# An iterated feed-forward over 25 chunks on one core: a new order of the passes, and the later parts' own rows scaled by GpSimd and added in PSUM

**Profile.** The page is one execution under the profiler, slowest core; times in us unless marked ns, Lnnn a source line. Parts: engine busy times, 40 slices in busy tenths (PEclk is TensorE's granted clock), DMA queues, the critical chain, the costliest instruction groups (busy, mean ns, idle before and its releaser), DMA issues.

```text
span 3807.1 us, 42139 instructions
## 1 busy us (share of the span) xinstructions
PE 1542.5 (41%) x7470; PEld 1310.1 (34%) x7470; DVE 3081.4 (81%) x7292; ACT 2453.4 (64%) x3821; POOL 2987.5 (78%) x2856
## 2 busy tenths in 40 slices
PE   2400000000000000000000059999998999999988
PEld 2300000000000000000000048877876788888866
DVE  7477777877777878777877858989998988888877
ACT  4344444444444444444444557899999999999976
POOL 6777777777777777777777659988887889999876
PEclk8755555555555555555555569999999999999999
DMA  7366666666666666666666620266667777787766
GB/s 202 130 201 219 215 213 212 220 220 220 219 215 213 213 218 212 225 215 213 214 219 219 229 86 13 56 164 157 165 162 177 182 189 194 194 193 194 178 163 157
DMA packets 631730, 713.59 MB, mean 187 GB/s; under 512 B 499785, under 2 KB 501866, under 8 KB 615269
## 3 DMA queue, kind: packets, MB, share of 16 engines
q1 hardware_dynamic: 546180, 480.32, 42.4%
q0 software_dynamic: 83824, 230.16, 20.6%
q10 hardware_dynamic: 1536, 1.18, 0.2%
HBM read 249.79 MB, written 349.24 MB: 157 GB/s over the span
## 4 chain that ended last, share of the span: by engine, by line
POOL 40%; PE 21%; issue 19%; DMA 7%; ACT 6%; DVE 4%; SPq 0%; ACTq 0%; DVEq 0%; POOLq 0%
POOL G L737 36%; PE ps L1682 18%; DMA G<-haug,idx 3%; DMA h2T<-turned 3%; POOL h L1286 3%; ACT hs L1381 2%; PE ps L1668 2%; ACT h L1369 1%; ACT th L1392 1%; DVE cst L1582 1%; DVE Hs L1600 1%; POOL rs L1293 1%; PE psum L1016 1%; ACT own L1338 1%; DVE cmv L1591 1%
## 5 line engine op out<-in xcount | busy, mean ns | idle before, releaser
L737 POOL DMA_INDIRECT G<-haug,idx x1612 | 1524.4, 946 | 497.5 <-issue 482.8
L1682 PE MATMUL ps<-WT,h2T 128*128 128x256 f32 x5880 | 1348.1, 383 | 64.1 <-DMA h2T<-turned 61.7
L1682 PEld LDWEIGHTS ps<-WT,h2T 128*128 128x128 f32 x5880 | 1096.9, 191 | 226.4 <-DMA h2T<-turned 84.6
L1286 POOL TENSOR_TENSOR h<-Hs,th 128x512 f32<-128x512 f32 x750 | 941.0, 1265 | 188.5 <-ACT th L1392 179.5
L973 DVE TENSOR_TENSOR_SCAN RS<-keep,psum 128x845 f32<-128x845 f32 x496 | 940.2, 1898 | 0.2
L1058 PE MATMUL psum<-AD,ones 128*128 128x512 f32 x2 | 2.1, 1142 | 2052.5 <-DVE AD L1075 2052.5
L1600 DVE SCALAR_TENSOR_TENSOR Hs<-ps,rs,b 128x256 f32<-128x256 f32 x1470 | 675.4, 460 | 153.8 <-PE ps L1682 136.2
L644 ACT ACTIVATE G<-RS 128x845 f32<-128x845 f32 x496 | 782.2, 1723 | 26.6 <-DVE RS L973 25.5
L636 ACT ACTIVATE decay<-el,ZC 128x4 f32<-128x4 f32 x124 | 37.1, 299 | 1045.1 <-DVE el L943 1045.1
L1058 PEld LDWEIGHTS psum<-AD,ones 128*128 128x128 f32 x2 | 0.5, 310 | 2052.8 <-DVE AD L1075 2052.8
L1582 DVE BATCH_NORM_STATS2 cst<-h 128x6 f32<-128x256 f32 x1470 | 547.7, 413 | 51.9 <-ACT h L1369 49.7
(11 more groups left out here) (161 smaller groups left out, 1175.5 us busy)
## 6 DMA issues: line engine op xcount, KB each, us to landing
sums<-G SPq DMA_DIRECT2D x124, 1716.0 KB, 6.6
turned<-hs SPq DMA_DIRECT2D x432, 256.0 KB, 2.4
G<-haug,idx POOLq DMA_INDIRECT x1612, 2.8
h2T<-turned SPq DMA_TRANSPOSE x432, 3.3
haug<-G SPq DMA_DIRECT2D x7, 924.0 KB, 3.7
X<-x SPq DMA_DIRECT2D x7, 784.0 KB, 21.6
own<-haug SPq DMA_DIRECT2D x5, 924.0 KB, 4.8
adz<-G SPq DMA_DIRECT2D x4, 830.5 KB, 32.3
```

Source lines behind the costliest of these rows:

```text
L737: pool.indirect_dma_start(out=G[:, u, t, :], out_offset=None, in_=haug[:, :], in_offset=bass.IndirectOffsetOnAxis(ap=idx[:, i % 2, u * T + ...
L1286: g.tensor_tensor(h1[:, q.t, 0:n], chunk_rows(Hs, q.j, q.w), th[:, q.t, 0:n], ALU.add).then_inc(s_add, 1)
L1682: last = nc.tensor.matmul(ps_g[q.u][:, a * C:(a + 1) * C], h2T[:, q.u, (a * 2 + k) * P:(a * 2 + k + 1) * P], WT[:, k, :], start=(k == 0), ...
```

**Timings so far.**

| | us |
|---|---|
| median of 3 runs (lowest, highest) | 3808.58 (3808.49, 3815.07) |
| the profiled execution, its own time | 3808.91 |
| its span in the trace | 3807.1 |
| start of the first tanh | 2236.6 |
| PE, DVE, ACT, POOL busy over the span | 1542.5, 3081.4, 2453.4, 2987.5 |

**Task.**

```python
def step(h, _):
    h = h + 0.01 * jnp.tanh(h)
    h = h * jax.nn.sigmoid(h)
    h = _layernorm(h, ln_w, ln_b)
    h = jnp.einsum('bsc,dc->bsd', h, W) + b
    return (h, None)
x = x + _L0_gnn_ref(_layernorm(x, axis=-1), edge_index, ...)   # attention, relu inside
x = x + _L0_ffn_ref(_layernorm(x, axis=-1)[None], ...)[0]      # 30 times step
```

**Change tried.** Five things change in `scan_ffn`; the attention layer stays as it is.

1. `ORDER` comes from the function `passes`: at each step it takes, of the chunks that are ready and whose last pass lies at least 10 passes back (7 back up to pass 93), the one with most passes left, where chunks 0 to 9 count as if they had 8 fewer left. So ten or more chunks are under way to the end. Chunks 0 to 9 are set aside between passes 263 and 340 with three or four passes left, which they make from pass 688 on; the last rounds are of chunks 0 to 9, ten passes apart.
2. There is no hardware loop; all 750 passes are written out.
3. Far and near follow the place in the order and not the chunk: far, far, near from pass 84 on, and chunk 24 always near. 424 passes are far, where 432 were. Two PSUM banks take PE's transposes where three did.
4. The own rows of the 35 later tiles are scaled by POOL in one instruction for a tile (was four on ACT). PE adds them to the scaled sums in PSUM, by products with the identity; DVE's addition goes, and its addition to `X` reads PSUM. Part plans start 80 passes apart, where it was 67, and have a tile every 11 passes, where it was 9.
5. SP turns a pass one step after it is sent, not two, and the stores of the result are cut in another way: before, at steps 283, 398 and 680 (14, 6 and 14 tiles) and three at the end; now, at steps 684, 688, 695 and 732 (8, 6, 8 and 7 tiles), then four at the end.

```diff
-LAG = 12
-JOIN, NA, NB = 7, 10, 17
-LATER = list(range(NA, NC))
-ORDER = (list(range(JOIN)) * LAG + list(range(NA)) * (ITERS - LAG) + (list(range(NA, NB)) + list(range(JOIN, NA))) * LAG
-         + LATER * (ITERS - LAG) + list(range(NB, NC)) * LAG)
-NEAR_J = [j for j in range(NC) if j % 3 == 0]
-FAR = [q >= FAR0 and j not in NEAR_J for q, j in enumerate(ORDER)]
-OUT = [0, JOIN, NA, NB, 20, 23, NC]
+def ready_at(j):
+
+    t = min(CH * j + CH, NT) - 1
+    if t < FT[FRONT]:
+        return 0
+    b = (t - FT[FRONT]) // QT + FRONT
+    first, every, _ = PLANS[b].at["ready"]
+    return first + every * (t - FT[b]) + 1
+
+
+ALL = ITERS * NC
+FAR0, EARLY = 84, 94
+APART, WIDE = JOIN, 10
+FAVOUR = 8
+
+
+def passes():
+
+    left, last, made = [ITERS] * NC, [-ALL] * NC, []
+    for q in range(ALL):
+        apart = APART if q < EARLY else WIDE
+        free = [j for j in range(NC) if left[j] and ready_at(j) <= q and q - last[j] >= apart]
+        j = max(free, key=lambda j: (left[j] - FAVOUR * (j < WIDE), -last[j], -j))
+        made.append(j)
+        left[j] -= 1
+        last[j] = q
+    return made
+FAR = [q >= FAR0 and q % 3 != 2 and j != NC - 1 for q, j in enumerate(ORDER)]
+DONE = {q + BEHIND + 2: j for j, q in SEEN.items()}
+OUT = [(10, 14), (14, 17), (17, 21), (21, NC), (0, 4), (4, 7), (7, 9), (9, 10)]
...
-    q = 24 + 67 * (b - FRONT - 1)
-    PLANS[b] = Plan(q, 8, q + 54, q + 62, q + 63, q + 64, q + 71, q + 72, 9, q + 130, q + 138, q + 141, 3)
+    q = 24 + 80 * (b - FRONT - 1)
+    PLANS[b] = Plan(q, 8, q + 54, q + 62, q + 63, q + 64, q + 70, q + 72, q + 72, 11, q + 141, q + 148, q + 151, 3)
...
-            for q in range(TOGETHER):
-                step(At(q))
-            with eng.Fori(0, LOOPS) as r:
-                for n in range(TOGETHER, TOGETHER + TURN):
-                    step(At(n, r))
-            for q in range(APART, ALL + after):
+            for q in range(ALL + after):
                 step(At(q))
...
-                q = p.on(-2)
-                if q.runs() and q.far:
+                q = p.on(-1)
+                if q.runs and q.far:
                     turn(q)
...
+            def own_tile(b, i):
+                if i == 0:
+                    pool.wait_ge(s_own[b], 16)
+                    pool.wait_ge(s_part, b + 1)
+                o = own[:, b % 2, i, 0:SUMS].rearrange("p (h f) -> p h f", h=H)[:, :, 0:HID]
+                g.tensor_tensor(o, o, part[:, b % 2, 1, i, :].unsqueeze(2).to_broadcast([P, H, HID]), ALU.mult).then_inc(s_ownt, 1)
...
-                if due(p, "own"):
-                    own_tile(*due(p, "own")).then_inc(s_ownt, 1)
...
                 if due(q, "both"):
                     b, i = due(q, "both")
-                    ch.add(added(b, i, i + 1, hs_rows(b, i, i + 1)))
+                    n = tiles_before(b) + i
+                    dve.wait_ge(s_joined, n + 1)
+                    added(b, i, i + 1, ps_m).then_inc(s_taken, 1)
...
+            def add_tile(b, i):
+                n = tiles_before(b) + i
+                pe.wait_ge(s_weighted, n + 1)
+                pe.wait_ge(s_ownt, n + 1)
+                wait_count(pe, s_taken, n)
+                to = heads(ps_m, HID)
+                nc.tensor.matmul(to, ident[:, :], heads(Hs[:, FT[b] + i, :], HID), start=True, stop=False)
+                nc.tensor.matmul(to, ident[:, :], heads(own[:, b % 2, i, :], HR), start=False, stop=True).then_inc(s_joined, 1)
...
             def step(p):
+                if due(p, "add"):
+                    add_tile(*due(p, "add"))
```

More of the change, by code:

```diff
@@ L82, with __init__, last @@
-NEAR_J = [j for j in range(NC) if j % 3 == 0]
-assert NC - 1 in NEAR_J
-FAR = [q >= FAR0 and j not in NEAR_J for q, j in enumerate(ORDER)]
+assert CH == 2 and SHORT == 1
+FT = [0, 4, 8, 14, 21, 28, 35, 42, NT]
+NF = len(FT) - 1
+FRONT = 3
+JOIN = FT[FRONT] // CH
+assert FT[FRONT] == CH * JOIN
+OWN_ACT = [2, 2, 3]
+assert all(b - a == QT for a, b in zip(FT[FRONT:], FT[FRONT + 1:]))
+HS = 100.0
+class Plan:
+    def __init__(self, fetch, pace, below, share, norm, scale, own, add, both, step, mean, root, ready, every):
+        n = QT
+        self.at = dict(fetch=(fetch, pace, n), below=(below, 1, 1), share=(share, 1, 1), norm=(norm, 1, 1),
+                       scale=(scale, step, n), own=(own, step, n), add=(add, step, n), both=(both, step, n),
+                       spread=(both + 1, step, n), mean=(mean, 1, 1), root=(root, 1, 1), ready=(ready, every, n))
+    def last(self, stage):
+        first, every, count = self.at[stage]
+        return first + every * (count - 1)
@@ new lines, with due @@
+PLANS = {FRONT: Plan(5, 3, 25, 33, 34, 35, 41, 43, 43, 4, 70, 77, 80, 2)}
+for b in range(FRONT + 1, NF):
+    q = 24 + 80 * (b - FRONT - 1)
+    PLANS[b] = Plan(q, 8, q + 54, q + 62, q + 63, q + 64, q + 70, q + 72, q + 72, 11, q + 141, q + 148, q + 151, 3)
+def due(q, stage):
+    for b, plan in PLANS.items():
+        first, every, count = plan.at[stage]
+        i = q.n - first
+        if 0 <= i < every * count and i % every == 0:
+            return b, i // every
+    return None
+def ready_at(j):
[5 more added lines that the diff above has]
+    return first + every * (t - FT[b]) + 1
@@ L87, in tally @@
+FORMER = []
+for q, j in enumerate(ORDER):
+    FORMER.append(SEEN.get(j))
+    SEEN[j] = q
+RT, RX, RV, G3 = 3, 5, 15, 3
+assert RV % G3 == 0 and FAR0 % G3 == 0 and ALL % G3 == 0
+FAR = [q >= FAR0 and q % 3 != 2 and j != NC - 1 for q, j in enumerate(ORDER)]
 def tally(marks):
@@ L119 @@
[L119 to L141, removed]
@@ L166, with __init__ @@
-HS = 100.0
-class At:
[L172 to L175, removed]
+AHEAD, BEHIND = 3, 2
+DONE = {q + BEHIND + 2: j for j, q in SEEN.items()}
+FINISHED = {DONE[d]: n + 1 for n, d in enumerate(sorted(DONE))}
+OUT = [(10, 14), (14, 17), (17, 21), (21, NC), (0, 4), (4, 7), (7, 9), (9, 10)]
+assert sorted(j for a, b in OUT for j in range(a, b)) == list(range(NC))
+class At:
+    def __init__(self, n):
+        self.n = n
+        self.runs = 0 <= n < ALL
+        if self.runs:
+            self.j, self.far = ORDER[n], FAR[n]
@@ L176, in __init__ @@
             self.w = SHORT if self.j == NC - 1 else CH
-            self.u, self.v, self.t = n % RX, n % RV, n % RT
-            self.far = FAR[n]
+            self.u, self.v, self.t, self.x = n % RX, n % RV, n % RT, NEARS[n] % 2
     def on(self, d):
[L181 to L193, removed]
+        return At(self.n + d)
@@ L1315, in step @@
                     roots(due(p, "root")[0])
-                if p.runs():
+                if p.runs:
                     add(p)
+                if due(p, "own"):
+                    own_tile(*due(p, "own"))
                 q = p.on(-3)
@@ L1642, in step @@
                     affine(lag, 1)
-                if p.r is None and p.n in DONE:
+                if p.n in DONE:
                     final(DONE[p.n])
-            iterate(dve, step, BEHIND + 2)
+            iterate(step, BEHIND + 2)
         def tensor(pe):
```

195 lines of the change are left out of this document (70 added, 125 removed).

**After the run.** New time over old: 0.988, so faster.

The changed kernel takes 3764.98 us (median of 4 runs, 3758.79 to 3770.09), the one before 3808.78 us. The ratio is 0.988, with a 95% interval of 0.9862 to 0.9898: faster by 44 us. 3782 was predicted, 27 faster. The profiled execution is the fastest of the four: 3758.79 us, with a span of 3757.0. A second group of runs gave 3763.27 us (3759.41 to 3765.71).

A forecast was written before the change was run, and what follows sets the result against it. PE was taken as busiest in the first and third stretches, ACT in the second. 2236.6 + 208 + 726 + 586 + 24 = 3780.6 us of span, plus 1.8, less 0.3, gave 3782 us; range 3752 to 3818.

The forecast's parts named there:

- Passes 434 to 749: Third stretch: floor 568 us, 6 of loss with ten apart and 12 for the stores, 586 us in all.
- 2.5 us are left over: Passes 434 to 749: a round of ten takes 18.7 us, above the 16.2 a round needs, so ten apart is enough.
- The first rival: Ten apart is not enough: PE loses 7.5% in both long stretches, the kernel takes 3839 us; chance 0.12.
- Passes 84 to 433: Second stretch: floor 655 us, 24 of PE's sums and 47 of loss, 726 us, between 699 and 754.
- With ACT relieved and the turn sent a step earlier I keep 47 of the remaining 75 us: Passes 84 to 433: loss over the floor, once the store's 10 us go, falls from 75 to 47 us.
- the 10 us of the store: Passes 84 to 433: 10 of the 85 us of loss go, since no store is sent there now.
- the collisions of `norm` and `mean`: Passes 84 to 433: these collisions of two parts stay, three times; the first rival counts 16 us for collisions.
- keeps the load of ACT even: Passes 434 to 749: the order far, far, near spreads ACT's work evenly; no size of its own.
- GpSimd's product: Later tiles: 28 products in passes 84 to 433 at 0.8 us each, 22 us, covered; from 0.73 to 1.28 each.
- The rival on GpSimd: Passes 84 to 433: product costs 1.28 us or more and blocks VectorE, loss 62 or more, kernel 3797 us; chance 0.15.
- VectorE's sums on PE: Passes 84 to 433: PE adds 28 tiles at 0.86 us, 24 us that count in full, without slack to hide them.
- The stores: Steps 684 to 732: 29 tiles in four pieces cost 12 us, from below 4, from above 20.

The follow-up runs named there:

- wide8: The changed kernel with passes of one chunk allowed 8 apart from pass 94 on, where it was 10: 3854.2 us.
- turn_late: The changed kernel with SP turning a pass two steps after its send, as before, not one: 3761.5 us.
- old_later: The changed kernel with the later parts' own rows scaled by ScalarE and added by VectorE, as before, without PE's sums: 3775.82 us.
- old_order_late: old_order with the turn moved back to two steps after the send: 3799.97 us, ratio to the kernel before 0.9986.
- near_by_chunk: The changed kernel with near and far set by the chunk's number, as before, in the new order: 3796.37 us.
- own_on_act: The changed kernel with only the scaling of the own rows back on ScalarE; PE still adds them in PSUM: 3768.21 us.
- small_late: The changed kernel with the turn two steps after the send and the stores of chunks 10 to 24 cut in seven: 3753.52 us.
- old_order: The changed kernel with the pass order, part plans and store tiles of the kernel before; new own-row handling, early turn and no loop stay: 3815.21 us.

**Why the prediction was right, and where it was off.**

**Passes 0 to 83** were forecast at 208 us and took 208.1: the 28 MATMULs of the sums count in full where PE has no gap.

**Passes 434 to 749** were forecast at 586 us and took 584.9. Ten apart is enough: passes 434 to 639 took 373.7 us against a floor of 369.7, no tanh waits for an affine step there, and wide8 shows that eight are not. The step "2.5 us are left over", from the round that takes 16.2 us at least, held. The first rival is refuted. The loss is where it was put, at the stores: 14.2 of 18.2 us lie in passes 640 to 748.

**Passes 84 to 433** were forecast at 726 us and took 704.4. The failed step is the term of the loss: "With ACT relieved and the turn sent a step earlier I keep 47 of the remaining 75 us". Over the 679 us of floor and sums it measured 25. One of its two reasons is wrong: turn_late, without the early turn, has the same 704.0. The other was sized too small. The new handling was to cost 24 us of sums and to take 28 off the loss, 4 net; by old_later it is worth 14 net. And the order with its plans and stores, which was to give the 10 us of the store, gives 21, by old_order_late against the changed kernel. These two, 10 and 11 us, make up the 22 by which the forecast was off, to within what one stretch can tell.

Where the 21 lie is seen in groups of thirty passes, counted from pass 84. The group with the large store takes 72.7 us in old_order_late and 60.7 in the changed kernel: 12, near the 10 that were taken off. Another takes 66.4 and 61.5. I had kept the collisions of `norm` and `mean` at their old price. In the new plan none of these groups takes over 63.8 us, where two of the kernel before took 69.1 and 73.3 (the latter with the large store). Which part of the remaining 9 us is the plan's, and which the order's, was not tried alone.

The even spacing of far and near, which was named for the third stretch ("keeps the load of ACT even") and priced nowhere, is not what I missed: the kernel before had it as well. near_by_chunk shows only that the new order needs it, for 16 us in the middle.

**GpSimd's product** was taken at 0.8 us, bounded from below by 0.73; it measured 0.61. The addition that gave the bound is not a bound. The rival on GpSimd is refuted: it asked for a product of 1.28 us or more and a loss of 62 us, the loss is 25, and POOL is busy 637.6 of 704.5 us. A price on VectorE is there all the same: its scaling, with both operands in SBUF, takes 0.92 us in the mean, where it took 0.65. It falls on an engine with slack (629.3 of 704.5 us busy). That GpSimd's product is what lengthens it was not tried alone.

**VectorE's sums on PE** were thought of as a cost of 24 us, covered by no one. By own_on_act against old_later they cost nothing net in the middle. PE was waiting there anyway, and VectorE got shorter. The floor is a bound and not a term to be added to a loss that stays the same.

**The stores** were forecast at 12 us. All of the loss in passes 640 to 748 is 14.2 us, 211.3 against a floor of 197.1. How much of it is the stores' is known only with the late turn: there smaller ones give 8 us (216.1 to 208.1 us from turn_late to small_late, and 3761.5 to 3753.5 in the whole). With the early turn they were not tried. "8 to 10 us" for each large store of the kernel before fits its end, where cutting it gave 7.4, and fits the middle only in part, where cutting gave 4.3 at the store and 1 in all.

**The loop** cost nothing, as forecast. **The end** took 22.4 us, for 24.

So the 50 us between the two profiled executions are: the order with its plans and stores 21 in the middle and 22 after it, and the new handling some 14, less 6 for the sums in passes 0 to 83 and 1 at the end. By the medians it is 44 in all, for the profiled execution of the changed kernel is its fastest, 6 us under the median.

**What to carry to other kernels.**

When many independent chains share in-order engines, ask for the shortest distance at which the bound engine never waits, and keep it to the last pass. Here 206 passes took 409 us where eight apart was allowed, and 371.1 and 372.1 us at ten and fifteen apart with the same late turn. When you change the order, spread the kinds of work evenly again, by place and not by object: the rule by object was even in the old order and cost 32 us in the new one. A large output store between the passes is best cut, since the short DMAs that the compute waits for come late behind it: cutting two of them gave 8 us in the kernel before.

**What the runs showed that was not expected.**

Turning a pass one step earlier made its data come later. In old_order the turns were issued in twos after two sends, and 206 passes fifteen apart took 19 us more; ScalarE waited for the send's buffer (15.5 us) and PE for the turned data (21.5 us). The sends were held back: SP waited 91.2 us at its turns for the landing of a send, and a send went out 0.9 us later after its tanh, in the median, than in the kernel before. The transposing DMAs also took longer from issue to landing, 3.6 us for 3.3. How much of the 19 us is due to each was not separated, but the first is the larger delay. And GpSimd's product of 256 columns with a broadcast operand, read in rows 65 apart, took 0.61 us, less than its addition of 256 columns in one row (0.73 us).
